# Two of a routed layer's top-2 choices alternate with the next sequence's statistics

## The chip, the cores and the metric

The kernel runs on one core of a Trainium2 chip. TensorE (PE, its weight loads PEld), VectorE (DVE), ScalarE (ACT) and GpSimd (POOL) compute, and SyncE (SP) issues most of the DMAs; each engine runs its own list of instructions in the written order and meets the others at semaphores. The metric is the time of one execution on the device, in microseconds, and lower is better.

## The reference

The input `x` has 4 sequences of 1024 tokens of 128 values. Three blocks follow each other, each on a layernorm of the running sum:

```python
x = x + 0.5 * ffn(layernorm(x))    # mixture of experts, top 2 of 8
x = x + lru(layernorm(x))          # linear recurrence over the 1024 tokens
x = x + 0.5 * ffn(layernorm(x))    # the same experts again

logits = x @ router_w.T + router_b
topk_val, topk_idx = jax.lax.top_k(logits, 2)
weights = softmax(topk_val)
# expert e: h1, h2 = split(x @ w1[e].T + b1[e]);  (silu(h1) * h2) @ w2[e].T + b2[e]
# a token's output is the weighted sum of its two experts' outputs

Bu = einsum('ph,blh->blp', B_norm, x)            # B, C, Lambda complex
xs = associative_scan(state = Lambda * state + Bu)
lru = einsum('hp,blp->blh', C, xs).real + D * x
```

## The kernel before, in words

Tokens that chose the same expert are sent to consecutive rows in DRAM (POOL's indirect DMAs, L518), and read back in 39 tiles of 256 rows, each of one expert (SP's DMAs, L438). TensorE multiplies a tile by its expert's weights, ScalarE and VectorE make the gate and split the result, and POOL scatters the outputs (L535). This happens twice, as f = 0 and f = 1. The change lies between the two, where the recurrence of all four sequences runs and the tokens of three of them are routed for f = 1; the fourth (LATE = 3) is routed beside the second pass's tiles.

Between the stages nothing is scheduled by a program: each engine's order is written out by hand, one loop over g, the sequence. VectorE does for g = 0 to 3:

- `add_recurrence(g)` (L1169): adds the recurrence's output, two halves, each as soon as TensorE has finished it (s_cx);
- `measure(ffn g)` (L817, L820): eight BN_STATS and eight BN_AGGR for the layernorm;
- `scales` (L833 to L842): the inverse root by Newton steps, a chain of small operations, after which ScalarE can normalise. For g = 1 and 2 it runs together with `row_weights(g - 1)` and `slots(g - 1)`, the rows to which the previous sequence's tokens go; POOL starts to send when `slots` is done (s_slot);
- `recurrence(g + 1)` (L1145 to L1162): the scan, on TensorE's products `bu(g + 1)`; it lets `cx(g + 1, False)` start (s_prod);
- `row_parts(g)` (L853), then `choose(g)` (L858 to L887): the two largest of eight logits, a chain of some 16 small operations, each waiting for the one before. Its operation `oh` (L877) is what TensorE's `rank(g)` waits for (s_oh), and its `dif` (L876) what ScalarE's `exp_dif(g)` waits for.

`link` and `linked` put a semaphore wait behind an operation whose result the next one reads. `together(a, b, ...)` takes one step of each chain in turn, so that another chain's operation stands in the place of that wait.

TensorE does for each g, in this order and with nothing in between:

```python
bu(g + 1); cx(g + 1, True)                        # L1441, L1460
transpose_rows(ffn g); logits(1, g)               # L1330, L1345
cx(g + 1, False)                                  # L1464, waits s_prod
rank(1, g)                                        # L1364 to L1369, waits s_oh
transpose_rows(lru g + 2)                         # L1330
```

ScalarE normalises (L582), copies the transposes out (L596), casts the rows' high parts (L605) and computes `exp_dif` (L620), also in a written order. POOL sends 42 row groups ahead of the second pass's first outputs, in the order of the sequences; at its sixth and twelfth send of sequence g it waits for `logits(1, g + 1)` and `rank(1, g + 1)`.

Of the kernel before, what the change touches and what calls it, by code (L numbers as in the profile page):

```python
# [14 lines left out]
BATCH, SEQ = 4, 1024  # L15
# [22 lines left out]
AHEAD_2 = 10  # L38
FIRST_PAUSE, SECOND_PAUSE = 6, 12
APART = 3  # L40
LATE = BATCH - 1
RANKED, LISTED = 5, 10
HALVES = 2 * BATCH
# [17 lines left out]
def macaron_block(nc, x, nu_log, theta_log, b_re, b_im, c_re_t, c_im_t, d_vec, gamma_log,  # L61
                  router_t, router_b, w1_t, b1_t, w2_t, b2, out):
    ctx = ExitStack()
    with ctx:
# [676 lines left out]
        def _(dve):  # L741
# [16 lines left out]
            def together(*chains):  # L758

                chains = list(chains)  # L760
                while chains:
                    for chain in list(chains):
                        if next(chain, "ended") == "ended":
                            chains.remove(chain)
# [48 lines left out]
            def measure(n):  # L813

                kind, f, g = order[n]
                for t in range(GT):
                    ins = V.bn_stats(bn[:, t, :], xres[:, g, t, :])  # L817
                link(ins)
                for t in range(GT):
                    ins = V.bn_aggr(mv[:, n % 4, t, :], bn[:, t, :])  # L820
                link(ins)

            def scales(n, count):

                if n + count > 2:

                    dve.wait_ge(s_xn, 2 * (n + count - 2))
                of = slice(n % 2, n % 2 + count)
                seen_of = mv[:, n % 4:n % 4 + count, :, :]

                r, r_i = rstd[:, of, :], rstd[:, of, :].bitcast(I32)
                v, minus_half_root, product = [newton[:, i, of, :] for i in range(3)]
                yield from linked(V.tensor_scalar(v, seen_of[:, :, :, 1], EPS, None, ALU.add))  # L833
                yield from linked(V.tensor_scalar(r_i, v.bitcast(I32), -0.5, float(0x5f3759df), ALU.mult, ALU.add))
                yield from linked(V.scalar_tensor_tensor(minus_half_root, v, -0.5, r, ALU.mult, ALU.mult))
                for step in range(3):
                    yield from linked(V.tensor_tensor(product, minus_half_root, r, ALU.mult))
                    ins = V.scalar_tensor_tensor(r, product, 1.5, r, ALU.add, ALU.mult)
                    if step < 2:
                        ins = V.scalar_tensor_tensor(minus_half_root, product, 1.5, minus_half_root, ALU.add, ALU.mult)  # L840
                    yield from linked(ins)
                V.scalar_tensor_tensor(shift[:, of, :], seen_of[:, :, :, 0], -1.0, r, ALU.mult, ALU.mult)\  # L842
                    .then_inc(s_rstd, count)
# [5 lines left out]
            def row_parts(f, g):  # L849

                n = number["ffn", f, g]
                dve.wait_ge(s_hi, f * BATCH + g + 1)
                V.tensor_tensor(rows16[:, 0, g, :, P:2 * P], xn[:, n % 2, :, :], rows16[:, 0, g, :, 0:P],  # L853
                                ALU.subtract).then_inc(s_low, 1)
# [9 lines left out]
            def choose(f, g):  # L864

                q = f * BATCH + g
                i = q % 2
                dve.wait_ge(s_logit, q + 1)
                yield from linked(V.tensor_tensor(lg[:, i, :, :], logit_bank(f, g)[:, 0:GT * NE].rearrange("p (t e) -> p t e", e=NE),
                                     over_t(rbb[:, :]), ALU.add))  # L870
                yield from pick(oh1, m1, i)
                yield from linked(V.scalar_tensor_tensor(lg[:, i, :, :].rearrange("p t e -> p (t e)"),
                                            oh1[:, i, :, :].rearrange("p t e -> p (t e)"), -BIG,
                                            lg[:, i, :, :].rearrange("p t e -> p (t e)"), ALU.mult, ALU.add))
                yield from pick(oh2, m2, i)
                V.tensor_tensor(dif[:, i, :], m2[:, i, :], m1[:, i, :], ALU.subtract).then_inc(s_dif, 1)  # L876
                V.tensor_tensor(oh[:, i, :, :], oh1[:, i, :, :], oh2[:, i, :, :], ALU.add).then_inc(s_oh, 1)  # L877
                yield
                dve.wait_ge(s_oh, q + 1)
                for half in range(2):  # L880
                    ins = V.tensor_reduce(seen1[:, i, half, :],
                                          oh[:, i, 0:(half + 1) * GT // 2, :].rearrange("p t e -> p e t"), AX, ALU.add)
                yield from linked(ins)
                if g > 0:

                    dve.wait_ge(s_lg, q)
                V.tensor_tensor(seen[:, f, 2 * g + 1:2 * g + 3, :], seen1[:, i, :, :],  # L887
                                seen[:, f, 2 * g, :].unsqueeze(1).to_broadcast([P, 2, NE]), ALU.add).then_inc(s_lg, 1)

            def row_weights(f, g):  # L890
                q = f * BATCH + g
                if (f, g) == (1, LATE):
                    yield from exponential(edif[:, q % 2, :], dif[:, q % 2, :], GT)
                else:

                    dve.wait_ge(s_edif, q + 1)
                yield from linked(V.tensor_scalar(den[:, :], edif[:, q % 2, :], 1.0, 2.0 * WS * WS, ALU.add, ALU.mult))
                yield from linked(V.reciprocal(wk[:, 0, :], den[:, :]))
                yield from linked(V.tensor_tensor(wk[:, 1, :], wk[:, 0, :], edif[:, q % 2, :], ALU.mult))
                for k in range(TOPK):  # L900
                    ins = V.tensor_copy(rows[:, k, g, :, P + 1:P + 2], wk[:, k, :].unsqueeze(2))
                yield from linked(ins)

            def slots(f, g):
                q = f * BATCH + g

                dve.wait_ge(s_rank, q + 1)
                yield from linked(V.tensor_tensor(slotf[:, :, :],
                                                  rank_bank(g)[:, 0:GT * NE].rearrange("p (t e) -> p t e", e=NE),
                                                  over_t(rev_f[:, NE:2 * NE]), ALU.add))  # L910
                for k, o in enumerate((oh1, oh2)):
                    ins = V.tensor_tensor(at_slot[:, k, :, :], slotf[:, :, :], o[:, q % 2, :, :], ALU.mult)
                yield from linked(ins)
                for k in range(TOPK):
                    ins = V.tensor_reduce(slot1[:, k, :], at_slot[:, k, :, :], AX, ALU.add)
                yield from linked(ins)
                for k in range(TOPK):
                    ins = V.tensor_copy(slot_i[:, k, f, g, :], slot1[:, k, :])  # L918
                ins.then_inc(s_slot, 1)
# [359 lines left out]
            for f in range(2):  # L1279
                if f > 0:  # L1280
                    for g in range(2):
                        add_outputs(0, g)
                        statistics(number["lru", 0, g])
                    add_outputs(0, 2)
                    measure(number["lru", 0, 2])
                    recurrence(0)
                    add_outputs(0, 3)
                    measure(number["lru", 0, 3])
                    for g in range(BATCH):

                        ffn = number["ffn", 1, g]
                        add_recurrence(g)
                        measure(ffn)
                        scale = scales(ffn, 2 if g + 2 < BATCH else 1)
                        if 0 < g < BATCH - 1:
                            together(scale, row_weights(1, g - 1), slots(1, g - 1))
                        else:
                            together(scale)
                        if g + 1 < BATCH:
                            recurrence(g + 1)  # L1300
                        if g < LATE:
                            row_parts(1, g)
                            together(choose(1, g))
                        if g == LATE - 1:
                            together(tile_table(1, LATE), row_weights(1, g), slots(1, g))
                            together(tile_list(1, 1))

                if f > 0:
                    late = late_sequence()
                expert_tiles(f, lambda *tile_of: tile(f, *tile_of))  # L1310
                act_low(NTILE - 1, 1, lambda u: f * NTILE + NTILE - 1 + u)
                for _ in late if f > 0 else tables:
                    pass
# [299 lines left out]
```

## Time and profile before

| | |
|---|---|
| time, median of 3 runs | 515.3 us (511.77 to 516.63) |
| the profiled execution's own time | 515.16 us |
| its span, first to last instruction | 513.4 us |
| busy share of the span | PE 87%, DVE 83%, PEld 77%, ACT 67%, POOL 59% |
| mean granted TensorE clock | 0.914 |

The times in the rows are microseconds from the span's start. The first pass over the experts ends about 222, the second begins at 318.73. The 1.8 us between span and time lie outside of all rows.

### The profile page before, as it was taken

Reading aid. Unit: us, or ns where it says so; the run is one execution under the profiler, and the core shown is the slowest. Engines: PE = TensorE matmul, PEld = TensorE weight load, DVE = VectorE, ACT = ScalarE, POOL = GpSimd, SP = SyncE. Lnnn points to the kernel's source line nnn. Section 1 sums busy time; section 2 is a strip of 40 time slices with the busy share of each in tenths; the row PEclk is TensorE's granted clock in tenths of the full one; section 3 lists DMA queues with packets and bytes.
Section 4 is the critical chain, followed back from the end, with each engine's and each line's share of the span. In section 5 each row is a group of like instructions: output and inputs, shape, how many; then the busy total and the mean of one; then the engine's idle time right before and its main releaser. Section 6 shows DMA issues by size and latency. Waiting matters only on the chain.

```text
span 513.4 us, 15691 instructions
## 1 busy us (share of the span) xinstructions
PE 445.0 (87%) x4586; PEld 393.4 (77%) x4586; DVE 427.7 (83%) x1404; ACT 344.3 (67%) x786; POOL 305.1 (59%) x307
## 2 busy tenths in 40 slices
PE   6782699999999999999889893999999999999930
PEld 2771499789999999976888892798877899999920
DVE  8988999789999997769998898589986677777771
ACT  4896178778888888856063541977677788888820
POOL 1077878777777777650002777777677775454560
PEclk9555599999999999999989996999999999999975
DMA  7961544344333343172001222452345343233166
GB/s 267 384 205 42 120 102 105 99 103 96 81 80 88 86 62 74 37 249 86 1 15 38 91 82 80 99 130 60 98 104 106 87 82 81 48 66 64 49 225 245
DMA packets 91230, 54.12 MB, mean 105 GB/s; under 512 B 70876, under 2 KB 81902, under 8 KB 91152
## 3 DMA queue, kind: packets, MB, share of 16 engines
q1 hardware_dynamic: 82064, 36.18, 28.0%
q0 software_dynamic: 9088, 16.94, 11.5%
q8 instruction: 44, 0.72, 0.6%
q14 instruction: 34, 0.28, 0.2%
HBM read 17.25 MB, written 23.24 MB: 79 GB/s over the span
## 4 chain that ended last, share of the span: by engine, by line
PE 48%; DVE 20%; SPq 14%; issue 7%; DMA 5%; ACT 4%; POOL 1%; DVEq 0%; ACTq 0%; POOLq 0%
PE bank L1489 9%; PE bank L1491 9%; PE bank L1490 9%; SPq L438 5%; PE bank L1511 4%; PE bank L1512 4%; PE bank L1513 4%; PE bank L1345 2%; SPq L431 2%; SPq L430 2%; DVE bn L817 2%; DVE xres L1131 2%; DVE wst L1247 2%; SPq L442 2%; PE bank L1460 2%
## 5 line engine op out<-in xcount | busy, mean ns | idle before, releaser
L535 POOL DMA_INDIRECT y<-yout,meta x156 | 165.4, 1061 | 84.3 <-issue 33.1
L518 POOL DMA_INDIRECT rows<-rows,slot_i x128 | 137.6, 1075 | 110.8 <-DVE slot_i L918 71.6
L1247 DVE SCALAR_TENSOR_TENSOR wst<-bank,bias,wst 128x256 f32<-128x256 f32 x312 | 149.4, 481 | 47.7 <-ACT wst L668 45.6
L1489 PE MATMUL bank<-xt_t,w1h 128*128 128x256 f16 x624 | 172.7, 277 | 13.3 <-DMA xt_t<-rows 11.4
L668 ACT ACTIVATE wst<-bank,bias 128x256 f32<-128x256 f32 x312 | 145.8, 473 | 54.0 <-PE bank L1491 45.4
L1490 PE MATMUL bank<-xt_t,w1h 128*128 128x256 f16 x624 | 172.5, 276 | 0.0
L1491 PE MATMUL bank<-xt_t,w1l 128*128 128x256 f16 x624 | 172.4, 276 | 0.0
L1511 PE MATMUL bank<-w2h,wst 128*128 x624 | 121.6, 219 | 0.2
L1513 PE MATMUL bank<-w2h,wst 128*128 x624 | 120.1, 219 | 0.0
L1512 PE MATMUL bank<-w2l,wst 128*128 x624 | 120.0, 219 | 0.0
L1253 DVE TENSOR_TENSOR wst<-wst 128x512 f16<-128x512 f32 x156 | 107.9, 692 | 3.8 <-ACT wst L676 3.6
L676 ACT CAST wst<-wst 128x512 f16<-128x512 f32 x156 | 95.3, 611 | 16.8 <-DVE wst L1247 14.1
L1489 PEld LDWEIGHTS bank<-xt_t,w1h 128*128 x624 | 61.9, 99 | 22.4 <-issue 17.2
L1491 PEld LDWEIGHTS bank<-xt_t,w1l 128*128 x624 | 61.9, 99 | 8.1
L1511 PEld LDWEIGHTS bank<-w2h,wst 128*128 128x128 f16 x624 | 60.9, 98 | 7.2 <-issue 3.0
L1490 PEld LDWEIGHTS bank<-xt_t,w1h 128*128 x624 | 61.9, 99 | 4.4
L582 ACT ACTIVATE xn<-xres,shift,rstd 128x128 f32<-128x128 f32 x96 | 38.2, 482 | 38.7 <-DVE shift L842 38.7
L1512 PEld LDWEIGHTS bank<-w2l,wst 128*128 128x128 f16 x624 | 60.9, 98 | 3.2
L1513 PEld LDWEIGHTS bank<-w2h,wst 128*128 128x128 f16 x624 | 61.0, 98 | 0.0
L686 ACT ACTIVATE yout<-bank,meta 128x128 f32<-128x128 f32 x156 | 48.6, 363 | 2.6 <-PE bank L1513 2.3
L1345 PEld LDWEIGHTS bank<-rwt,xnt 128*128 128x128 f32 x128 | 22.6, 273 | 2.2 <-issue 2.1
L1345 PE MATMUL bank<-rwt,xnt 128*128 128x8 f32 x128 | 22.7, 315 | 1.3 <-ACT xnt L596 1.3
(235 smaller groups left out, 479.6 us busy)
## 6 DMA issues: line engine op xcount, KB each, us to landing
rows<-rows SPq DMA_DIRECT2D x16, 256.0 KB, 4.0
yin<-y SPq DMA_DIRECT2D x8, 512.0 KB, 5.6
wst<-in_w_t SPq DMA_DIRECT2D x6, 512.0 KB, 8.8
y<-yout,meta POOLq DMA_INDIRECT x156
rows<-padrow SPq DMA_DIRECT2D x18, 130.0 KB
xres<-in_x SPq DMA_DIRECT2D x8, 256.0 KB, 5.0
yin<-in_w_t SPq DMA_DIRECT2D x4, 512.0 KB, 6.6
rows<-rows,slot_i POOLq DMA_INDIRECT x128, 2.3
```

The lines of the kernel that those rows point to most:

```text
L518: pool.indirect_dma_start(out=rows_dram[f], out_offset=bass.IndirectOffsetOnAxis(ap=slot_i[:, k, f, g, t:t + 1], axis=0), in_=rows[:, k, g ...
L535: pool.indirect_dma_start(out=y_dram[f], out_offset=bass.IndirectOffsetOnAxis(ap=meta_i[:, t % METAS, r, 0:1], axis=0), in_=yout[:, t % OU ...
L668: nc.scalar.activation(gate[:, j, :], up_bank(f, t, j)[:, 0:SLOT], ACT.Silu, scale=1.0 / WS, bias=bias[:, j, t:t + 1]).then_inc(s_gate[j], 1)
L676: nc.scalar.copy(acth[:, t % BUFS, 2 * half:2 * half + 2, :], act[:, 2 * half:2 * half + 2, :]).then_inc(s_acth[half], 1)
L1247: V.scalar_tensor_tensor(act[:, j, :], up_bank(f, t, j)[:, SLOT:], bias[:, HB + j, t:t + 1], gate[:, j, :], ALU.add, ALU.mult).then_inc(s_ ...
L1253: V.tensor_tensor(actl[:, t % BUFS, h2, :], act[:, h2, :], acth[:, t % BUFS, h2, :], ALU.subtract).then_inc(s_actl[half], 1)
L1489: T.matmul(o, w1h[:, bass.ds(at, P)], xt_t[:, t % STEP, 0, :], start=True, stop=False)
L1490: T.matmul(o, w1h[:, bass.ds(at, P)], xt_t[:, t % STEP, 1, :], start=False, stop=False)
L1491: ins = T.matmul(o, w1l[:, bass.ds(at, P)], xt_t[:, t % STEP, 0, :], start=False, stop=True)
L1511: T.matmul(o, acth[:, t % BUFS, c, rs], w2h[:, bass.ds(at, P)], start=False, stop=False)
L1512: T.matmul(o, acth[:, t % BUFS, c, rs], w2l[:, bass.ds(at, P)], start=False, stop=False)
L1513: ins = T.matmul(o, actl[:, t % BUFS, c, rs], w2h[:, bass.ds(at, P)], start=False, stop=(c == HB - 1 and r == 1))
```

## The change

`choose(1, 0)` and `choose(1, 1)` no longer stand behind `row_parts`. They stand after the next sequence's `add_recurrence`, where their steps alternate with `measuring`, the statistics as a chain. `row_weights` and `slots` of sequences 0 and 1 start five steps after the scales instead of with them. `choose(1, 2)` keeps its place.

```diff
+RANK_AFTER = 5
...
+            def measuring(n):
+
+                kind, f, g = order[n]
+                for t in range(GT):
+                    ins = V.bn_stats(bn[:, t, :], xres[:, g, t, :])
+                    if t < GT - 1:
+                        yield
+                yield from linked(ins)
+                for t in range(GT):
+                    ins = V.bn_aggr(mv[:, n % 4, t, :], bn[:, t, :])
+                    if t < GT - 1:
+                        yield
+                yield from linked(ins)
+
+            def later_by(steps, chain):
+
+                for _ in range(steps):
+                    yield
+                yield from chain
...
                         add_recurrence(g)
-                        measure(ffn)
+                        if 0 < g < LATE:
+                            together(measuring(ffn), choose(1, g - 1))
+                        else:
+                            together(measuring(ffn))
                         scale = scales(ffn, 2 if g + 2 < BATCH else 1)
-                        if 0 < g < BATCH - 1:
-                            together(scale, row_weights(1, g - 1), slots(1, g - 1))
+                        if 0 < g < LATE:
+                            together(scale, later_by(RANK_AFTER, row_weights(1, g - 1)), later_by(RANK_AFTER, slots(1, g - 1)))
                         else:
                             together(scale)
                         if g + 1 < BATCH:
                             recurrence(g + 1)
                         if g < LATE:
                             row_parts(1, g)
+                        if g == LATE - 1:
                             together(choose(1, g))
-                        if g == LATE - 1:
                             together(tile_table(1, LATE), row_weights(1, g), slots(1, g))
                             together(tile_list(1, 1))
```

On VectorE, before, `choose(1, 0)` ends here and `add_recurrence(1)` with its statistics follows (bank is the PSUM tile that TensorE fills, xres the running sum, bn and mv the statistics):

```order
L862 TENSOR_TENSOR oh<-tmp,rr 128x64 [waits s_chain]
L876 TENSOR_TENSOR dif<-m 128x8 [waits s_chain]
L877 TENSOR_TENSOR oh<-oh 128x64
L881 TENSOR_REDUCE seen<-oh 128x8 [waits s_oh]
L881 TENSOR_REDUCE seen<-oh 128x8
L887 TENSOR_TENSOR seen<-seen 128x16 [waits s_chain]
L1169 TENSOR_TENSOR xres<-xres,bank 128x512 [waits s_cx] x2
L817 BN_STATS bn<-xres 128x6 [waits s_x2]
L817 BN_STATS bn<-xres 128x6 x7
```

The same place in the changed kernel, where the line numbers are 21 higher from the new functions on:

```order
L874 TENSOR_TENSOR rows<-xn,rows 128x8x128 [waits s_hi,s_prod]
L1190 TENSOR_TENSOR xres<-xres,bank 128x512 [waits s_cx] x2
L828 BN_STATS bn<-xres 128x6 [waits s_x2]
L890 TENSOR_TENSOR lg<-bank,rbb 128x64 [waits s_logit]
L828 BN_STATS bn<-xres 128x6
L879 TENSOR_REDUCE m<-lg 128x8 [waits s_chain]
```

The choice's first operation now stands behind the addition's wait for s_cx and behind the first BN_STATS; its `oh` (L898 there) comes in the thirteenth round, after all eight BN_STATS and five BN_AGGR.

On VectorE, before, the slots begin with the scales' first operation:

```order
L833 TENSOR_SCALAR newton<-mv 128x16 [waits s_xn,s_chain]
L897 TENSOR_SCALAR den<-edif 128x8 [waits s_edif]
L908 TENSOR_TENSOR slotf<-bank,rev_f 128x64 [waits s_rank]
L834 TENSOR_SCALAR rstd<-newton 128x16 [waits s_chain]
L898 RECIPROCAL wk<-den 128x8 [waits s_chain]
```

In the changed kernel:

```order
L859 SCALAR_TENSOR_TENSOR rstd<-newton,rstd 128x16 [waits s_chain]
L861 SCALAR_TENSOR_TENSOR newton<-newton 128x16
L858 TENSOR_TENSOR newton<-newton,rstd 128x16 [waits s_chain]
L918 TENSOR_SCALAR den<-edif 128x8 [waits s_edif]
L929 TENSOR_TENSOR slotf<-bank,rev_f 128x64 [waits s_rank]
```

The wait for s_rank moved behind five more steps of the scales. On TensorE nothing moved; this is the place of `rank(1, 0)`, the same in both kernels (line numbers of before), between `cx(1, False)` and the transposes of the next recurrence:

```order
L1464 MATMUL bank<-c_pow,states 128x128 x15
L1364 MATMUL bank<-oh,before 128x64 [waits s_slot,s_oh]
L1367 MATMUL bank<-oh,ones 128x56
L1367 MATMUL bank<-oh,ones 128x48
L1367 MATMUL bank<-oh,ones 128x40
L1367 MATMUL bank<-oh,ones 128x32
L1367 MATMUL bank<-oh,ones 128x24
L1367 MATMUL bank<-oh,ones 128x16
L1367 MATMUL bank<-oh,ones 128x8
L1369 MATMUL bank<-seen,ones 128x64
L1330 MATMUL bank<-ident,xn 128x128 [waits s_xnt,s_xn]
L1330 MATMUL bank<-ident,xn 128x128 x3
```

ScalarE's, POOL's and SP's orders are the same in both kernels as well.

## Rows read from the trace of the kernel before

**Rows 1.** Busy time between the stages, one window: PE, PEld, DVE, ACT, POOL, PEclk, DMA.

```profile
235.00:310.00 75.00, 67.09 (x496) 61.85 (x493) 68.41 (x295) 31.81 (x72) 23.96 (x24) 0.95 0.17 54
```

**Rows 2.** The chain that ended last, between the stages: start, us, what.

```profile
273.61 0.49 PE bank L1330 x4
...
275.30 3.72 PE bank L1441 x16
279.02 4.46 PE bank L1460 x40
...
290.53 0.14 DVE oh L877
290.72 0.20 PE bank L1364
```

**Rows 3.** TensorE in order of time: start, us, engine, line, tiles [idle before <-releaser].

```profile
267.34 6.04 PE L1464 MATMUL bank<-c_pow,states 128*128 128x128 f32 x32
273.21 0.19 PE L1364 MATMUL bank<-oh,before 128*128 128x64 f16 x1
...
286.52 4.02 PE L1464 MATMUL bank<-c_pow,states 128*128 128x128 f32 x32
290.72 0.20 PE L1364 MATMUL bank<-oh,before 128*128 128x64 f16 x1 [0.18 <-DVE oh L877]
...
312.94 0.44 PE L1374 MATMUL bank<-bt_pow,ones 128*64 128x39 f32 x2 [3.57 <-DVE bt_pow L952]
...
318.73 0.39 PE L1489 MATMUL bank<-xt_t,w1h 128*128 128x256 f16 x1 [3.45 <-DMA xt_t<-rows]
```

**Rows 4.** VectorE in order of time, around the choice of sequence 0.

```profile
267.52 0.23 DVE L869 TENSOR_TENSOR lg<-bank,rbb 128x64 f32<-128x64 f32 x1
...
270.69 0.22 DVE L877 TENSOR_TENSOR oh<-oh 128x64 f16<-128x64 f32 x1
...
271.45 0.68 DVE L1169 TENSOR_TENSOR xres<-xres,bank 128x512 f32<-128x512 f32 x1
273.41 0.69 DVE L1169 TENSOR_TENSOR xres<-xres,bank 128x512 f32<-128x512 f32 x1 [1.28 <-PE bank L1464]
274.13 1.65 DVE L817 BATCH_NORM_STATS2 bn<-xres 128x6 f32<-128x128 f32 x8
275.81 0.64 DVE L820 BATCH_NORM_AGGREGATE mv<-bn 128x2 f32<-128x6 f32 x8
276.49 0.17 DVE L833 TENSOR_SCALAR newton<-mv 128x16 f32<-128x16 f32 x1
```

**Rows 5.** VectorE where chains alternate: statistics with scales, and a choice with scales.

```profile
12.05 0.28 DVE L1179 BATCH_NORM_STATS2 bn<-xres 128x6 f32<-128x128 f32 x1
12.25 0.15 DVE L834 TENSOR_SCALAR rstd<-newton 128x8 int32<-128x8 int32 x1
...
18.66 0.22 DVE L869 TENSOR_TENSOR lg<-bank,rbb 128x64 f32<-128x64 f32 x1
18.79 0.17 DVE L833 TENSOR_SCALAR newton<-mv 128x8 f32<-128x8 f32 x1
```

**Rows 6.** Windows of 0.5 us, columns as in Rows 1: where the granted clock changes.

```profile
264.50:265.00 0.50, 0.50 (x7) 0.50 (x6) 0.50 (x2) 0.42 (x1) 0.00 (x0) 1.00 0.00 0
265.00:265.50 0.50, 0.50 (x5) 0.50 (x4) 0.50 (x2) 0.50 (x2) 0.00 (x0) 0.50 0.00 0
...
271.50:272.00 0.50, 0.50 (x5) 0.50 (x4) 0.50 (x2) 0.00 (x0) 0.00 (x0) 0.68 0.00 0
...
312.50:313.00 0.50, 0.07 (x1) 0.07 (x2) 0.34 (x2) 0.00 (x0) 0.50 (x1) 0.79 0.43 133
...
323.00:323.50 0.50, 0.50 (x6) 0.47 (x5) 0.00 (x0) 0.50 (x3) 0.39 (x1) 0.97 0.01 1
```

**Rows 7.** POOL in order of time: its first send ahead, and the first output.

```profile
278.36 0.96 POOL L518 DMA_INDIRECT rows<-rows,slot_i  x1 [47.38 <-DVE slot_i L918]
...
334.72 0.99 POOL L535 DMA_INDIRECT y<-yout,meta  x1 [1.08 <-ACT yout L686]
```

## The prediction

> **What bounds the kernel now.** The change touches only the stretch between the two passes, so the first view is the busy time of that stretch: of 75 us TensorE is busy 67.09 and VectorE 68.41 [rows 1]. Two engines that full can't both set the pace all the time, and the shares don't say which does where. The second view, the chain of waits, does. From the end of `rank(1, 0)` it runs along TensorE: transposes of the next recurrence at 273.61, `bu` at 275.30, `cx` from tokens at 279.02; later it comes over VectorE's choice, `oh` at 290.53, into `rank(1, 1)` at 290.72 [rows 2]. From one rank to the next are 290.72 - 273.21 = 17.51 us [rows 3]. The reader should keep two things from this: TensorE's list is a ring in which the next recurrence's transposes stand behind `rank`, and `rank` stands behind VectorE's `oh`.
>
> The third view is TensorE and VectorE side by side at these two ranks. At the first, `cx(1, False)` runs from 267.34 for 6.04 us, to 273.38, while VectorE makes the choice: its first operation starts at 267.52, `oh` ends at 270.69 + 0.22 = 270.91 [rows 3, 4]. So the choice lies wholly beside `cx`, and rank's `oh` is there 2.3 us ahead of its start at 273.21. VectorE even waits 1.28 us for the second half of `cx` [rows 4]. At the second rank TensorE waited 0.18 us for `oh` [rows 3]: there the choice and `cx(2, False)`, 286.52 to 290.54, end almost together. Before the change, then, VectorE's choice is the work that fills the time of `cx`.
>
> **The change part by part.** *Moving the choices.* In the changed order VectorE goes from `row_parts` straight to the addition, which waits for `cx(1, False)`. That wait ends no sooner than before: `cx` needs the states, made ahead of `row_parts`, and TensorE's logits, and the choice is in neither. So the second half of the addition starts at 273.41 and the first BN_STATS at 274.13, as now [rows 4]. What is new is the queue behind that wait: the whole choice, and through `oh` TensorE's rank and all that follows in TensorE's list.
>
> When does `oh` come? Start to start, a BN_STATS that alternates with another chain takes 12.25 - 12.05 = 0.20 us, and a choice's operation of 64 elements 18.79 - 18.66 = 0.13 [rows 5], so a round of both takes 0.33. The choice's first operation starts at 274.13 + 0.20 = 274.33, its eighth 7 x 0.33 = 2.31 later, at 276.64. From there the partner is BN_AGGR, 0.08 each (0.64 for eight), and a round is bounded by the choice's own step: 3.17 us from its first operation to `oh` are 12 steps and a short one of about 0.09, so 0.257 each [rows 4]. Five such steps bring `dif` to 277.93; `oh` starts 0.09 later and ends at 278.24, 4.11 after the first BN_STATS. TensorE follows about 0.05 behind (290.53 + 0.14 against 290.72 [rows 2]), at 278.29 instead of 273.21. **Delay at the first rank: 5.1 us.**
>
> At the second rank the same sum starts from the end of `cx(2, False)`, 290.54 [rows 3]: 0.03 to the addition and 0.72 to the first BN_STATS, as 273.38, 273.41 and 274.13 follow each other [rows 3, 4], then 4.11 and 0.05: 295.45 against 290.72. **Delay at the second rank: 4.7 us**, on top of the first. Could something between the ranks take up part of the first delay? All of it is TensorE's own list: the chain goes over `bu` and `cx` from tokens [rows 2] and not over the scan that VectorE does meanwhile. So no: 9.8 us.
>
> *What VectorE saves.* Statistics and choice now take 2.36 us (274.13 to 276.49) and 3.93 us (267.52 to 271.45) [rows 4]. Alternated, the scales start at 278.24 + 0.54 (as 270.91 stands to 271.45) + 0.24 for three BN_AGGR = 279.02, so both take 4.9 us. The saving of 1.4 us per sequence lies on an engine that waits for `bu` next, and I cost it at nothing; if VectorE were the bound it would be a gain of 2.8 us.
>
> The Trainium skill, page VectorE: DVE Perf Modes, section The DRAIN you can't avoid, speaks against such a saving: after a VectorE operation the pipe is emptied before the next one starts, whether or not a semaphore stands between. The trace differs: the next operation started 0.20 us after a BN_STATS of 0.28 us [rows 5]. By the page's rule the two chains would come one after the other, and the sum would be that of the third rival below.
>
> *TensorE's clock.* TensorE will now stand still from 273.38 to 278.29, 4.9 us, and about as long at the second rank. The granted clock fell from 1.00 to 0.50 (2.4 to 1.2 GHz) twice in this part of the trace, at 265.0 and at about 312.7, the second within an idle time of 3.57 us [rows 3, 6]. I expect it to fall in both new gaps. It came back at about 271.8 in the first case, 6.8 us later with TensorE busy in all of the windows shown, and at about 323.0 in the second, 4.3 us after TensorE resumed at 318.73 [rows 3, 6]. What it costs is half of the TensorE work that falls in it. The eight transposes, 0.49 us per four [rows 2], and rank would take some 1.15 us more and put `bu` off by that: it starts 275.30 - 273.21 = 2.1 us after rank now, so 3.25 at the low clock. From there half of the time up to the clock's return is lost: 1.15 + (4.3 - 3.25) / 2 = 1.7 us with the one row, 1.15 + (6.8 - 3.25) / 2 = 2.9 with the other. Behind the new gaps stand rank, transposes and a wait for ScalarE's copies, not the expert pass's dense matmuls, so the case is nearer to the row from this same stretch: I take **2.7 us per gap, 5.4 in all**, with 0 (no fall) and 5.8 as ends.
>
> *Slots five steps later.* A step of the scales is no longer than one of the choice, 0.257, so at most 1.3 us. POOL's first send, 278.36 - 276.49 = 1.87 us after the scales' start now [rows 4, 7], comes at 279.02 + 1.3 + 1.87 = 282.2, up to 3.9 us later. After its sends ahead POOL had to wait 1.08 us for the second pass's first output [rows 7]. That output moves by the whole sum, and what POOL waits for on the way, logits and rank of the next sequence, moves by no more; so this part costs nothing. If the choices were on time, 1.08 of the 1.3 us would still be hidden there, and 0.2 shown.
>
> *The rest.* `exp_dif` stands ahead of the copies of the next transposes in ScalarE's list, but these transposes come after rank, so it adds nothing. SP's queue keeps its order, and `choose(1, 2)` and the tables keep their place; the second pass, whose first matmul is at 318.73 now [rows 3], starts later by the sum and runs as before.
>
> The sum is 5.1 + 4.7 + 5.4 = 15.2 us on the profiled execution's 515.16 us: 530.4. That execution lies 0.1 below the median, so the number stands for the median too.
>
> **The rivals.** *First, VectorE is the bound (not slower).* Then the alternation gives its 2.8 us and rank is no wait: 515.2 - 2.8 = 512.4. For it: 68.41 of 75 us busy, more than TensorE [rows 1]. It decides if TensorE has 5 us of other work ahead of rank. Against it: its list has none, and rank already had to wait for `oh` once [rows 3]. *Second, only the order counts.* TensorE's clock stays at 1.00: 515.2 + 9.8 = 525.0; with a fall at one rank, 527.7. For it: in the idle time that ended at 312.94 the clock was still up at 312.5, some 3 us in [rows 3, 6], so a gap must be long. Against it: the new ones are longer still. *Third, the two chains don't overlap.* The choice ends as if it followed the statistics: 274.13 + 2.36 + 3.39 (267.52 to 270.91) = 279.88 instead of 278.24 [rows 4], 1.6 us more per sequence, 533.6. It decides if the waits of two chains hold each other up; against it stand the start-to-start times of [rows 5]. *Fourth, the stretch hangs on POOL.* If the second pass starts by the rows' landing, only POOL's 3.9 us show: 519.1. Against it: POOL had 1.08 us to spare [rows 7], and it waits for rank itself.
>
> **How the numbers follow.** Forecast 0.64, first rival 0.06, second 0.17, third 0.08, fourth 0.05. The predicted time is the forecast's. Its own range, 3.4 to 5.8 us for the clock and some 2 us to either side, as the three runs before lie up to 3.5 apart from their median, is 526.5 to 533.2. The 8 in 10 take in the second and third rival, 525.0 and 533.6, with a little beyond each: 524.5 to 534.5. A measurement of this kernel can tell about 1% (5.2 us) from no change. Faster by that is only a first rival with further gains, 0.02; the rest of it and the fourth fall within, 0.09; slower has 0.89.
>
> **What would show it.** In the changed kernel's profile TensorE must show, twice, an idle time of about 5 us ahead of rank's first matmul, ended by `oh`; VectorE must wait for `cx` where the choice stood, some 4 us ahead of the first half of the addition and over 1 us ahead of the second; `oh` must end about 4.1 us after the first BN_STATS; rank to rank must be 22.2 us plus the clock's loss instead of 17.5; the clock must stand at 0.50 after each gap; the second pass's first matmul must be near 334, and POOL must wait longer for the first output. I am wrong if TensorE's gaps are under 3 us, if the clock stays at 1.00, or if the second pass's first matmul stands where it is now.

## The result and the profile after

The changed kernel takes 530.3 us (median of 6 runs, 528.53 to 534.64), the kernel before 514.2 us beside it (6 runs, 511.77 to 516.63). The ratio is 1.032 [1.028, 1.037]: the change costs about 16 us. (In brackets, here and below, stands the 95% interval; it and the ratio come from the single runs, so a ratio can differ a little from the quotient of two medians.) The profiled execution took 529.43 us, its span is 527.7 us, and its mean granted TensorE clock 0.904.

TensorE of the changed kernel, in order of time, from the recurrence of sequence 1 to the second pass (columns as in Rows 3):

```profile
267.49 4.09 PE L1488 MATMUL bank<-c_pow,states 128*128 128x128 f32 x32
276.45 0.24 PE L1388 MATMUL bank<-oh,before 128*128 128x64 f16 x1 [4.87 <-DVE oh L898]
...
276.78 1.95 PE L1354 MATMUL bank<-ident,xn 128*128 128x128 f32 x8
279.40 5.47 PE L1465 MATMUL bank<-xnt,bt_pow 128*128 128x256 f32 x16 [0.68 <-ACT xnt L597]
284.71 4.63 PE L1484 MATMUL bank<-k_lag,xnt 128*128 128x128 f32 x40
...
292.38 5.55 PE L1488 MATMUL bank<-c_pow,states 128*128 128x128 f32 x32
302.81 0.23 PE L1388 MATMUL bank<-oh,before 128*128 128x64 f16 x1 [4.89 <-DVE oh L898]
...
311.54 4.63 PE L1484 MATMUL bank<-k_lag,xnt 128*128 128x128 f32 x40
...
319.20 5.57 PE L1488 MATMUL bank<-c_pow,states 128*128 128x128 f32 x32
...
334.83 0.39 PE L1513 MATMUL bank<-xt_t,w1h 128*128 128x256 f16 x1 [3.77 <-DMA xt_t<-rows]
```

The reader is to see the two bracketed waits in the rows of `rank` (L1388). In [rows 3] `rank` followed `cx` at once and at its second time waited 0.18 us; now it stands still for 4.87 and 4.89 us, and `oh` ends both waits. From rank to rank are 302.81 - 276.45 = 26.36 us instead of 17.51, and the second pass starts at 334.83 instead of 318.73. Times are best compared as such distances: a trace can reach the stretch between the passes earlier or later by itself. `row_parts` of sequence 0, ahead of which all lists are the same, starts at 267.47 here and at 266.33 in the trace of before, so 1.1 of the 16.1 us are not the change's.

VectorE at the first of these places: `row_parts` (L874), the addition, where statistics and choice begin to alternate, a later round of both, `oh`, and the scales; then the same at the second place, in fewer rows:

```profile
267.47 1.22 DVE L874 TENSOR_TENSOR rows<-xn,rows 128x1024 f16<-128x1024 f32 x1
269.70 0.69 DVE L1190 TENSOR_TENSOR xres<-xres,bank 128x512 f32<-128x512 f32 x1 [1.01 <-PE bank L1488]
271.61 0.69 DVE L1190 TENSOR_TENSOR xres<-xres,bank 128x512 f32<-128x512 f32 x1 [1.22 <-PE bank L1488]
272.33 0.29 DVE L828 BATCH_NORM_STATS2 bn<-xres 128x6 f32<-128x128 f32 x1
272.54 0.21 DVE L890 TENSOR_TENSOR lg<-bank,rbb 128x64 f32<-128x64 f32 x1
272.67 0.28 DVE L828 BATCH_NORM_STATS2 bn<-xres 128x6 f32<-128x128 f32 x1
...
275.06 0.23 DVE L880 TENSOR_TENSOR tmp<-lg,m 128x64 f32<-128x64 f32 x1
...
275.32 0.23 DVE L881 TENSOR_TENSOR tmp<-tmp,rev_f 128x64 f32<-128x64 f32 x1
...
276.17 0.22 DVE L898 TENSOR_TENSOR oh<-oh 128x64 f16<-128x64 f32 x1
...
277.14 0.17 DVE L854 TENSOR_SCALAR newton<-mv 128x16 f32<-128x16 f32 x1
...
295.50 0.69 DVE L1190 TENSOR_TENSOR xres<-xres,bank 128x512 f32<-128x512 f32 x1 [2.28 <-PE bank L1488]
...
298.69 0.29 DVE L828 BATCH_NORM_STATS2 bn<-xres 128x6 f32<-128x128 f32 x1
...
302.54 0.22 DVE L898 TENSOR_TENSOR oh<-oh 128x64 f16<-128x64 f32 x1
```

In [rows 4] the choice ran beside `cx` and `oh` ended at 270.91, before the addition. Now `oh` ends at 276.39, 4.06 us after the first BN_STATS, and at the second place at 302.76, 4.07 after it. Both chains together became shorter: from 272.33 to the scales at 277.14 are 4.81 us, and apart they took 2.36 + 3.93.

The granted clock of the changed kernel, the whole stretch and then where it changes (columns as in Rows 1):

```profile
235.00:325.00 90.00, 75.20 (x500) 68.06 (x497) 67.18 (x291) 32.99 (x74) 26.15 (x26) 0.85 0.15 48
...
276.00:276.50 0.50, 0.05 (x2) 0.06 (x3) 0.50 (x6) 0.21 (x1) 0.00 (x0) 0.66 0.00 0
...
283.00:283.50 0.50, 0.50 (x4) 0.45 (x3) 0.00 (x0) 0.26 (x1) 0.50 (x1) 1.00 0.40 133
...
293.00:293.50 0.50, 0.50 (x5) 0.50 (x5) 0.22 (x1) 0.50 (x3) 0.50 (x1) 0.73 0.00 0
...
296.50:297.00 0.50, 0.50 (x6) 0.50 (x5) 0.00 (x0) 0.00 (x0) 0.20 (x2) 0.86 0.65 202
...
300.00:300.50 0.50, 0.00 (x0) 0.00 (x0) 0.50 (x4) 0.00 (x0) 0.46 (x1) 0.55 0.01 0
...
310.00:310.50 0.50, 0.50 (x3) 0.38 (x3) 0.00 (x0) 0.00 (x0) 0.20 (x2) 0.71 0.00 0
...
320.50:321.00 0.50, 0.50 (x5) 0.50 (x4) 0.43 (x3) 0.00 (x0) 0.37 (x1) 0.53 0.00 0
...
323.50:324.00 0.50, 0.50 (x4) 0.50 (x4) 0.42 (x3) 0.50 (x1) 0.30 (x1) 0.55 0.39 125
```

The PEclk column says 0.85 over the stretch; [rows 1] have 0.95. It fell in the first gap (window 276.0) and was back at 283.0, and fell in the second (300.0) and came back in the window of 310.0. It also stood at the low level from about 293.3 to 296.6 and from 320.5 to about 324, with TensorE busy in all of these windows. The prediction has neither of these two falls.

POOL's first send ahead and its first output, against [rows 7]:

```profile
280.23 0.96 POOL L519 DMA_INDIRECT rows<-rows,slot_i  x1 [48.76 <-DVE slot_i L939]
...
350.33 0.99 POOL L536 DMA_INDIRECT y<-yout,meta  x1 [5.03 <-ACT yout L687]
```

The sends begin 1.87 us later than before, while the wait for the first output grew from 1.08 to 5.03 us: the slots are no nearer to the end than they were.

### The profile page after: what moved, and what is told of

The parts are those of the page before. It is cut to its first block, busy times and chain, and to the rows that moved or that the text cites. A ratio compares the mean times of both kernels' runs of the same rounds, so it can differ in the third digit from the quotient of the medians.

```text
span 527.7 us, 15691 instructions
## 1 busy us (share of the span) xinstructions
PE 451.6 (86%) x4586; PEld 397.7 (75%) x4586; DVE 426.4 (81%) x1404; ACT 344.8 (65%) x786; POOL 302.9 (57%) x307
## 4 chain that ended last, share of the span: by engine, by line
PE 52%; DVE 19%; SPq 13%; issue 6%; DMA 5%; ACT 4%; POOL 1%; DVEq 0%; POOLq 0%; ACTq 0%
PE bank L1513 9%; PE bank L1515 9%; PE bank L1514 9%; SPq L439 5%; PE bank L1535 4%; PE bank L1536 4%; PE bank L1537 4%; PE bank L1488 4%; PE bank L1369 3%; PE bank L1465 2%; SPq L432 2%; SPq L443 2%; SPq L431 2%; DVE wst L1268 2%; ACT xn L583 2%
## 5 line engine op out<-in xcount | busy, mean ns | idle before, releaser
L536 POOL DMA_INDIRECT y<-yout,meta x156 | 163.0, 1045 | 89.9 <-ACT yout L687 44.5
L583 ACT ACTIVATE xn<-xres,shift,rstd 128x128 f32<-128x128 f32 x96 | 38.2, 482 | 31.1 <-DVE shift L863 31.1
L597 ACT COPY xnt<-bank 128x512 f32<-128x512 f32 x24 | 13.3, 584 | 21.6 <-PE bank L1354 21.6
L1369 PEld LDWEIGHTS bank<-rwt,xnt 128*128 128x128 f32 x128 | 21.4, 261 | 2.3 <-issue 2.1
```

Source lines behind the costliest of these rows:

```text
L536: pool.indirect_dma_start(out=y_dram[f], out_offset=bass.IndirectOffsetOnAxis(ap=meta_i[:, t % METAS, r, 0:1], axis=0), in_=yout[:, t % OU ...
```

## The experiments

The theory: `rank` waits for `oh`, everything on TensorE is queued behind `rank`, and the clock falls in the wait. The rivals: VectorE's total work sets the pace, the later slots reach the end over POOL, or the waits alone cost and the clock nothing. Each ratio is against the kernel before, run beside the experiment on the same chip. None of these kernels leaves out any computation; the idle products write to a bank that nobody reads there.

**The later slots alone.** The choices go back behind `row_parts`; the slots stay five steps late.

```diff
-                        if 0 < g < LATE:
-                            together(measuring(ffn), choose(1, g - 1))
-                        else:
-                            together(measuring(ffn))
+                        together(measuring(ffn))
...
-                        if g == LATE - 1:
                             together(choose(1, g))
+                        if g == LATE - 1:
```

> Only the later slots are kept; the choices stand behind row_parts again. Theory (TensorE's rank waits for a choice that now stands behind the addition): rank is on time again, rank to rank 17.5 us, and POOL's later start of at most 1.3 us is nearly covered by its 1.08 us of slack: within 1.5 us of the kernel before, 513 to 516. Rival (the later slots hold POOL, and POOL the second pass): most of the loss stays, over 522.

Measured: 514.66 against 515.33 us, ratio 0.9996 [0.9959, 1.0033]. The slots cost nothing that can be measured. TensorE in this run, both ranks and the second `cx`:

```profile
276.91 0.20 PE L1385 MATMUL bank<-oh,before 128*128 128x64 f16 x1 [0.48 <-DVE oh L898]
...
290.23 5.55 PE L1485 MATMUL bank<-c_pow,states 128*128 128x128 f32 x32
295.62 0.19 PE L1385 MATMUL bank<-oh,before 128*128 128x64 f16 x1
```

The long waits are gone; 0.48 us are left at the first rank. The middle row is worth keeping for later: `cx` at 5.55 us, here too, in the order of the kernel before.

**The moved choices alone.**

```diff
-RANK_AFTER = 5
+RANK_AFTER = 0
```

> Only the moved choices are kept; the slots start with the scales again (later by 0 steps). Theory: all of the loss stays, 528 to 532, with gaps of 4.9 us ahead of both ranks. Rival (the later slots hold POOL): under 520.

Measured: 532.85 against 515.33 us, ratio 1.0356 [1.0298, 1.0413]. The whole loss is in the moved choices; the waits in front of the two ranks are 4.87 and 4.88 us in this trace.

**The queue behind `rank` taken away.** VectorE keeps the changed order. On TensorE `rank(1, g - 1)` moves behind `bu(g + 1)`, where its `oh` has long come; ScalarE's `exp_dif` moves behind the copies of the next transposes.

```diff
                         if g + 1 < BATCH:
                             bu(g + 1)
+                            if 0 < g < LATE:
+                                rank(1, g - 1)
                             cx(g + 1, True)
...
-                        if g < LATE:
+                        if g == LATE - 1:
                             rank(1, g)
...
-                        exp_dif(1, g)
                         if g + 2 < BATCH:
                             transposed(number["lru", 0, g + 2])
+                        exp_dif(1, g)
```

> The changed kernel, but in TensorE's list the ranks of sequences 0 and 1 stand behind bu of the next recurrence, and in ScalarE's list exp_dif stands behind the copies of the next transposes, so that transposes and bu no longer queue behind the choice. VectorE's order is that of the changed kernel. Theory: the gaps close and with them the falls of the clock; what is left is VectorE's own ring, cx 4.0 + addition 0.7 + 4.8 + scales 2.8 + scan 5.8 = 18.1 us against 17.5 per sequence, so 514 to 518. Rival (the later choice or the alternation itself is what costs, wherever rank stands): 526 or more.

Measured: 517.87 against 515.33 us, ratio 1.0039 [1.0007, 1.0072]. Of 3.2% some 0.4% are left, with the same VectorE order: so the loss was the queue, not VectorE's work. (Both moves were made together; the share of each isn't shown.) TensorE in this run, both ranks and the second pass:

```profile
281.60 0.19 PE L1388 MATMUL bank<-oh,before 128*128 128x64 f16 x1
...
299.86 0.19 PE L1388 MATMUL bank<-oh,before 128*128 128x64 f16 x1
...
324.49 0.39 PE L1513 MATMUL bank<-xt_t,w1h 128*128 128x256 f16 x1 [3.65 <-DMA xt_t<-rows]
```

No rank waits. (The second pass starts 5.8 us later than in [rows 3], but this trace reaches the stretch 3.0 us later already: ScalarE normalises for sequence 0's experts at 263.68, and before at 260.64.) From rank to rank are 18.26 us, 0.75 more than the 17.51 of before. The chain that ended last runs over three engines now, from VectorE's scales over ScalarE's normalising (L583) and TensorE's logits (L1369) into `cx` (L1488), the addition (L1190) and both of VectorE's chains:

```profile
284.89 2.41 ACT xn L583 x6
...
288.78 1.83 PE bank L1369 x16
290.61 4.05 PE bank L1488 x32
...
294.68 0.70 DVE xres L1190
```

The choice no longer fills the time of `cx`, and VectorE waits there instead, 0.98 and 1.21 us in front of the two halves of the addition. The expectation had the scan in this ring in place of normalising and logits; the scan ends at 290.54, within 0.1 us of the logits, so its sum of 18.1 came out although the chain went the other way.

**The gaps filled.** The changed kernel, with 20 matmuls of no use in front of `rank(1, 0)` and `rank(1, 1)`, so that TensorE works while it waits.

```diff
-            def idle_products(count):
+            def idle_products(count, into=up_ps[2]):
...
                             cx(g + 1, False)
+                        if g < LATE - 1:
+                            idle_products(20, up_ps[0])
                         if g < LATE:
                             rank(1, g)
```

> The changed kernel with 20 idle products of 128x512 (0.216 us each, 4.3 us) on TensorE ahead of the ranks of sequences 0 and 1, into a bank that is free there. They only keep TensorE busy in the two gaps. Theory: the waits for oh stay (9.8 us over the kernel before), the clock no longer falls there and its part goes: 523 to 527. Rival (only the order counts, the clock's fall costs next to nothing): 529 or more.

Measured: 523.99 against 515.33 us, ratio 1.0179 [1.014, 1.0219], against 1.032 without them. TensorE in this run, the first fill, both ranks, `bu` behind the first and `cx` ahead of the second:

```profile
271.86 4.48 PE L1416 MATMUL bank<-ones 128*128 128x512 f16 x20
276.89 0.20 PE L1388 MATMUL bank<-oh,before 128*128 128x64 f16 x1 [0.56 <-DVE oh L898]
...
278.99 3.72 PE L1465 MATMUL bank<-xnt,bt_pow 128*128 128x256 f32 x16 [0.78 <-ACT xnt L597]
...
290.21 5.55 PE L1488 MATMUL bank<-c_pow,states 128*128 128x128 f32 x32
...
300.65 0.20 PE L1388 MATMUL bank<-oh,before 128*128 128x64 f16 x1 [0.57 <-DVE oh L898]
```

And its clock beside both ranks:

```profile
276.50:277.00 0.50, 0.11 (x4) 0.11 (x5) 0.50 (x6) 0.21 (x1) 0.00 (x0) 1.00 0.00 0
...
302.00:302.50 0.50, 0.00 (x0) 0.00 (x0) 0.43 (x4) 0.50 (x2) 0.50 (x1) 1.00 0.00 0
```

`oh` comes no earlier (276.89 against 276.45), but the clock stays at 1.00 at both ranks, and `bu` takes 3.72 us instead of 5.47 and more. So the loss has two parts: the clock behind the gaps some 6 us (530.3 - 523.99; 7.4 by the difference of the ratios, 0.0144 of 515 us, and the two intervals don't touch), and some 9 that stay. Rank to rank is 23.76 here, 2.60 less than in the changed kernel, and 6.25 over the 17.51 of before: the 4.7 of the wait, and 1.53 by which `cx` in the fourth row is longer than the 4.02 of [rows 3]. So what stays is mostly the waits, but not the waits alone: all three `cx` are slow in this trace (6.09, 5.55 and 5.57 us), at places that the fills don't reach.

**Choice first, then statistics.** The moved choice and the statistics one after the other, not in turn.

```diff
-                            together(measuring(ffn), choose(1, g - 1))
+                            together(choose(1, g - 1))
+                            together(measuring(ffn))
```

> The changed kernel, but the choice of sequences 0 and 1 stands ahead of the next sequence's statistics instead of alternating with them; everything else as changed. Theory (rank waits for oh, and only the time to oh counts): oh comes 3.4 us after the addition instead of 4.1, so rank is 0.7 earlier per sequence, and the 1.4 us that VectorE loses by not alternating lie beside bu: 527 to 530.5, no slower than the changed kernel's 530.3. Rival (VectorE's total work is the bound): 1.4 us more per sequence, 533.

Measured: 528.0 against 513.93 us, ratio 1.0273 [1.0209, 1.0337]. TensorE's two ranks in this run:

```profile
278.03 0.20 PE L1389 MATMUL bank<-oh,before 128*128 128x64 f16 x1 [4.20 <-DVE oh L898]
...
303.94 0.23 PE L1389 MATMUL bank<-oh,before 128*128 128x64 f16 x1 [4.20 <-DVE oh L898]
```

One after the other the two chains take longer (2.36 + 3.93 us in [rows 4], against 4.81), but `oh` comes 0.67 us sooner after `cx`: each gap is that much shorter than 4.87. The intervals of the two kernels overlap, so a gain over the changed kernel isn't shown; a loss, as VectorE's total work as the bound would have it, isn't either. The alternation itself lengthens the way to `oh`.

**Filling the wait for the second pass.** In the kernel before, TensorE also waits 3.57 and 3.45 us around the tables of the second pass [rows 3], and the clock falls in the first of these and is back only at about 323.0 [rows 6]. The kernel before, with idle products around them:

```diff
+                    idle_products(14)
                     tile_row_of(1)
+                    idle_products(3)
                     tile_biases(1)
+                    idle_products(14)
```

> The kernel before with 31 idle products (128x512, 0.216 us each) on TensorE where it waits ahead of the second pass: 14 behind the last rank, 3 behind the tile list, 14 behind the biases. If the clock's fall there (0.50 from about 312.7 to 323.0) costs what falls in it, 4.3 us of matmuls at half clock, some 2 us are to be had: ratio 0.995 to 0.998. Rival (the pass's first tiles wait for ScalarE, VectorE or rows anyway): no change.

Measured: 511.49 against 513.93 us, ratio 0.996 [0.9924, 0.9996]. An interval so close to 1 asks for a second measurement, with more runs:

> The fill at the second pass's start once more, with more rounds. If its gain is the 4.3 us of matmuls that no longer run at half clock, it is there again: ratio 0.995 to 0.998, interval clear of 1. If the first gain was chance, 0.998 to 1.002.

Measured: 514.5 against 513.28 us, ratio 1.0012 [0.9981, 1.0042]. The gain didn't come again. Yet the fill did what it was meant to. The second pass's first matmul in the second of these runs, and POOL's first output:

```profile
320.05 0.28 PE L1489 MATMUL bank<-xt_t,w1h 128*128 128x256 f16 x1 [0.86 <-DMA xt_t<-rows]
...
335.89 0.99 POOL L535 DMA_INDIRECT y<-yout,meta  x1 [1.08 <-ACT yout L686]
```

The matmul takes 0.28 us, not the 0.39 of [rows 3], so the clock is up when the pass starts; a difference in the kernel's time isn't shown. The distances say why. From the third `rank` to this matmul, which waits for the rows' DMA in both kernels, are 320.05 - 310.15 = 9.90 us, and 318.73 - 308.97 = 9.76 before. From there to the first output are 15.84 us, and 334.72 - 318.73 = 15.99 before [rows 3, 7]. The quicker matmuls brought the first output only 0.15 us nearer, as the rival in the expectation has it: the start of the pass waits for other things.

**Filling the first recurrence too.** The same, with idle products also ahead of and between the transposes of sequence 0, where the clock fell in the kernel before (265.0 in [rows 6]).

```diff
-            def transpose_rows(n):
+            def transpose_rows(n, idle=0):
...
                 for c in range(2):
+                    if c == 1 and idle:
+                        idle_products(idle)
...
+                        if g == 0:
+                            idle_products(3)
                         if g < LATE:
-                            transpose_rows(number["ffn", 1, g])
+                            transpose_rows(number["ffn", 1, g], 4 if g == 0 else 0)
```

> As the fill at the second pass's start, and 7 idle products more in the two waits for ScalarE inside the transposes of sequence 0, where the clock fell to 0.50 at 265.0 for 6.8 us in the profile before and stretched cx(1, False) from about 4.0 to 6.0 us. If that fall is due to these two waits: 2 to 3 us less than the kernel before's other gains, ratio 0.990 to 0.995. Rival (it comes back at the next loosely filled place): as the fill at the start alone.

Measured: 512.25 against 513.93 us, ratio 0.9974 [0.9937, 1.001]: no difference that can be measured. In its trace the three `cx` take 4.09, 5.55 and 4.07 us: the first is quick now, and the second slow. The first run with the start's fill alone has the same three values, so that these products moved the fall isn't shown.

**`rank` behind `bu` in the order of before, with both fills.** VectorE's order of before with the slots late, `rank` and `exp_dif` moved as above, and the fills of the run before this one (their lines are shown there).

```diff
                             bu(g + 1)
+                            if 0 < g < LATE:
+                                rank(1, g - 1)
                             cx(g + 1, True)
...
-                        if g < LATE:
+                        if g == LATE - 1:
                             rank(1, g)
```

> The kernel before's VectorE order with the slots five steps later, TensorE's ranks of sequences 0 and 1 behind bu, ScalarE's exp_dif behind the copies, and both fills. The choices again fill the time of cx and no transposes queue behind rank. Theory: up to 0.4 us less per sequence than both fills alone, as rank no longer waits for oh: ratio 0.988 to 0.995. Rival (VectorE is then the longer ring): as both fills or slower.

Measured: 511.95 against 513.93 us, ratio 0.9988 [0.9951, 1.0025]. TensorE's ranks in this run:

```profile
274.76 0.19 PE L1387 MATMUL bank<-oh,before 128*128 128x64 f16 x1
...
292.07 0.19 PE L1387 MATMUL bank<-oh,before 128*128 128x64 f16 x1
```

17.31 us from rank to rank, against 17.51: with the choice on time, moving `rank` gains 0.2 per sequence, which no measurement of this kernel shows. It is the only one of the twelve traces in which all three `cx` are quick (4.09, 4.05 and 4.09 us), and its time isn't shown to differ either.

**Short fills in every sequence.** The kernel before with the fills of the second pass's start, and two and three idle products behind the transposes.

```diff
                             transpose_rows(number["ffn", 1, g])
+                            idle_products(2)
                             logits(1, g)
...
                             transpose_rows(number["lru", 0, g + 2])
+                            idle_products(3)
```

> The fill at the second pass's start, and 2 idle products behind each sequence's transposes and 3 behind the next recurrence's, in TensorE's waits for ScalarE's copies (0.4 and 0.8 us). The profiles show short falls of the clock inside cx that cost 1.5 us each, in this order of work and in the changed one. If the waits before them bring them about, they go: 1.5 to 3 us less than the fill at the start alone. Rival (these waits are too short to matter, and the products only lengthen TensorE's list): the same or slower.

Measured: 514.23 against 513.28 us, ratio 1.0015 [0.9981, 1.005]: no difference. The first `cx` of its trace is slow in spite of the fills:

```profile
266.31 6.76 PE L1464 MATMUL bank<-c_pow,states 128*128 128x128 f32 x32
```

So idle products in these places don't keep such a fall away. No version here is shown to beat the kernel before.

## Why the prediction came out as it did, step by step

**The wait of `rank`: as forecast.** The prediction put TensorE's gaps at about 4.9 us each and `oh` 4.11 us after the first BN_STATS; the trace has 4.87 and 4.89, and 4.06 and 4.07. That the queue behind `rank` turns this into time is shown by the run with `rank` behind `bu`.

**Two chains in turn: as forecast.** A round at the start is 272.67 - 272.33 = 0.34 us (0.33 forecast), a later step 275.32 - 275.06 = 0.26 (0.257), and both chains take 4.81 us (4.9). The choice's first operation starts 0.21 us after a BN_STATS of 0.29 us: the third rival is excluded. The Trainium skill, page VectorE: DVE Perf Modes, section The DRAIN you can't avoid, has an operation wait until the pipe behind the one before is empty. The same section lets a next operation that isn't held start earlier, and points to the page's section Two Vector instructions with no wait between them, by which only a held one waits for all before it to finish. With that the rows agree; the prediction drew on the first of these sentences alone.

**The clock in the gaps: as forecast in size.** From `rank` to `cx` from tokens are 276.45 to 284.71, 8.26 us, and 302.81 to 311.54, 8.73. In the kernel before they were 5.65, from `rank` at 273.21 [rows 3] to this row of its trace:

```profile
278.86 4.63 PE L1460 MATMUL bank<-k_lag,xnt 128*128 128x128 f32 x40
```

So each gap cost 2.6 and 3.1 us of clock where 2.7 was taken, and the filled gaps gave back some 6 us of the kernel's time. The second rival is excluded by both. The terms came near as well: `bu` starts 2.95 us behind each rank (3.25 forecast), and takes 1.75 and 2.22 us more than the 3.72 of before (1.8 forecast). The reason given for the second rival, that a gap must be long, isn't borne out: in the second gap the clock fell in the window of 300.0, some 2 us after TensorE had stopped, and in the first some 4.6 us after.

**VectorE's wait for `cx`: missed.** "Some 4 us ahead of the first half of the addition" was forecast, and 1.01 and 2.28 were measured. The step took the 6.04 us of `cx(1, False)` in [rows 3] as a property of the kernel. That value was `cx` with the clock down since 265.0; in the trace of after the same `cx` takes 4.09 us, and ends 1.8 us earlier. The logits ahead of it are quicker too (1.92 us against 3.04), so `cx` had run 1.2 us when VectorE came from `row_parts`, at 268.69; before it was 0.2 us.

**Where the clock falls: missed.** The forecast kept the falls of before where they were and added two. In the trace of after the fall at 265.0 is absent, which takes 1.95 us off `cx(1, False)`; instead `cx(2, False)` and `cx(3, False)` take 5.55 and 5.57 us, some 1.5 more each than at the full clock. These falls aren't the change's alone: the run with the slots alone, whose choices stand where they stood before, has a `cx` of 5.55 us as well. They are more frequent in the traces with the changed order (last section), but with one or two traces of each kernel it stays open whether the change brings them about.

The second pass's start shows how this adds up. It moved by 334.83 - 318.73 = 16.1 us where 15.2 was forecast. Up to the first rank it is 3.24 us, not 5.1: this trace reaches the stretch 1.1 us later, and without the fall at 265.0 logits and `cx` take 1.1 and 1.95 us less. From rank to rank it is 8.85 (4.7 + 2.7 forecast, and 1.5 of the slow `cx`). From there it is 4.01 (2.7 forecast): 3.1 of the clock, 0.5 as the slow `cx(3, False)` takes the place of a wait of 0.83 us for the third choice, and 0.4 behind the third rank. That the total came so near the forecast is partly luck: falls gone and falls new nearly cancel. The span grew by 14.3 us only, so 1.8 came back within or behind the second pass; what gave them back isn't shown by any run, and two runs of one kernel differ by as much: from the second pass's first matmul to the end of the span are 192.8 and 190.9 us in the two runs with the start's fill.

**Slots and POOL: as forecast.** POOL's first send stands 280.23 - 277.14 = 3.09 us after the scales' start (1.3 + 1.87 = 3.17 forecast; it is only 1.87 us later than before, not 3.9, as the scales start at 277.14 and not at 279.02), its wait for the first output grew, and the slots alone measure 0.9996. The fourth rival is excluded. So is the first, VectorE as the bound: VectorE's time for the two chains fell from 6.29 to 4.81 us per sequence, and the kernel became slower.

## What to carry to other kernels

Before work is moved on an engine to save time there, look for the consumer that waits for it in another engine's list, and for all that is queued behind that consumer: a choice that became 1.5 us cheaper per sequence cost 16 us because it came after the work that it used to lie beside. Where a producer moves back, try to move its consumer back too: with `rank` behind `bu` nearly all of the loss was gone, though nothing was won over the kernel before. Each gap on TensorE cost twice here, once as a wait (4.9 us) and once at the low clock behind it (2.6 and 3.1 us), so the clock's rows belong in the sum, but a slow matmul group in a single profile isn't a property of its place.

## What the runs showed that was not expected

The granted clock fell while TensorE was busy, not only in gaps: in the changed kernel's window of 293.0 TensorE works for the whole 0.50 us at a mean of 0.73, and the `cx` around it takes 5.55 instead of 4.02 us. [Rows 6] already show such a fall, at 265.0 between two windows in which TensorE is busy throughout; the prediction took it as fixed to its place. Which `cx` it hits differs from run to run, even of one kernel: in the two runs with the start's fill the three `cx` take 4.09, 5.55 and 4.07 us, and 5.58, 4.02 and 4.07. In the six traces with `choose` and `rank` where they stood before, one of the first two `cx` is slow and the third isn't; in the four with the moved choices and `rank` in its old place, two or all three are. What brings these falls about isn't shown.

A clock kept up is not always time gained. In the gaps ahead of `rank` the fills brought 6 us. Ahead of the second pass, where they took the first matmul from 0.39 to 0.28 us, the pass's first output came 0.15 us nearer, and no gain is shown (1.0012 [0.9981, 1.0042]).
